# A four-layer graph network: two weight products taken on the summed rows of the edge chunks and not on the node rows

## What was changed

In the edge stages of L1 and L3 the chunk's sums are also taken transposed (two matmuls of 128 columns, with the gathered rows as the weights), ScalarE copies them out of PSUM, two matmuls of 256 columns multiply them with `w_neigh` or `w_l3`, and ScalarE copies the product for the scatter. A matmul with one column of `near` as its weights gives the row that the next chunk carries. The node stages no longer transpose and multiply the sums: `sage` multiplies the loaded row by the reciprocal degree and adds it to the product with `w_self` on VectorE, `gcn` adds it to the node row. Some lags and buffers change with that. The diff, cut to its core:

```diff
+        weight_of = {2: w_neigh, 4: w_l3}
+        turn_of = {2: 0, 4: 1}
...
-            rounds(pool, NC, [(0, gather), (4, scatter)])
+            rounds(pool, NC, [(0, gather), (6 if run in weight_of else 4, scatter)])
...
-            rounds(dve, NC, [(0, columns), (2, weigh), (3, targets)])
+            rounds(dve, NC, [(0, columns), (2, weigh), (4 if run in weight_of else 3, targets)])
...
-            rounds(pe, NC, [(2, add)])
+
+            def add_turned(c, s, t):
+                q = turn_of[run]
+                pe.wait_ge(near_made.sem, near_made.at(c, run=run))
+                pe.wait_ge(carried.sem, carried.at(c, run=run))
+                if started(c, 2):
+                    pe.wait_ge(featured.sem, featured.at(c - 2, run=q))
+                nc.tensor.matmul(bank[s % 2][0:1, 0:w], near[:, s, 0:1], got[:, s, 0:w], start=True, stop=True)
+                for h in range(2):
+                    last = nc.tensor.matmul(bank[2 + s % 2][:, h * P:(h + 1) * P], got[:, s, h * P:(h + 1) * P],
+                                            near[:, s, :], start=True, stop=True)
+                last.then_inc(summed.sem, 1)
+
+            def project(c, s, t):
+                q = turn_of[run]
+                pe.wait_ge(featured.sem, featured.at(c, run=q))
+                if started(c, 2):
+                    pe.wait_ge(copied.sem, copied.at(c - 2, run=run))
+                for h in range(2):
+                    last = nc.tensor.matmul(bank[4 + s % 2][:, 0:D], feat[1][:, s % 2, h, 0:P],
+                                            weight_of[run][:, h, :], start=h == 0, stop=h == 1)
+                last.then_inc(projected.sem, 1)
+            if run in weight_of:
+                rounds(pe, NC, [(2, add_turned), (3, project)])
+            else:
+                rounds(pe, NC, [(2, add)])
...
-            rounds(act, NC, [(2, carry), (3, collect)])
+
+            def features(c, s, t):
+                q = turn_of[run]
+                act.wait_ge(summed.sem, summed.at(c, run=run))
+                if started(c, 2):
+                    act.wait_ge(projected.sem, projected.at(c - 2, run=q))
+                nc.scalar.activation(feat[1][:, s % 2, :, 0:P],
+                                     bank[2 + s % 2][:, 0:D].rearrange("p (h n) -> p h n", h=2),
+                                     ACT.Copy).then_inc(featured.sem, 1)
+
+            def collect_projected(c, s, t):
+                q = turn_of[run]
+                act.wait_ge(projected.sem, projected.at(c, run=q))
+                if started(c) or run:
+                    act.wait_ge(scattered[s], landed(run, t) - 16)
+                nc.scalar.activation(done[:, s, 0:D], bank[4 + s % 2][:, 0:D], ACT.Copy).then_inc(copied.sem, 1)
+            if run in weight_of:
+                rounds(act, NC, [(2, carry), (3, features), (4, collect_projected)])
+            else:
+                rounds(act, NC, [(2, carry), (3, collect)])
...
-            def mean(g, s, t):
-                dve.wait_ge(loaded[s], loads(2, t))
-                if started(g, 2):
-                    dve.wait_ge(c_up.sem, c_up.at(g - 2))
-                for j in range(J):
-                    last = v.tensor_scalar(mix[:, s % 2, j, :], ring_s[:, s, j, 0:D], rdeg[:, bass.ds(g, 1), j],
-                                           None, ALU.mult)
-                last.then_inc(c_mean.sem, 1)
-
             def residual(g, s, t, k):
                 z = ring_z[:, s, :, :]
                 if k == 0:
+                    dve.wait_ge(loaded[s], loads(2, t))
                     dve.wait_ge(c_mul.sem, c_mul.at(g))
                     if started(g, 2):
                         dve.wait_ge(c_out.sem, c_out.at(g - 2))
-                    v.tensor_tensor(z, psum2(MUL[s % 2]), row2(b1_row), ALU.add).then_inc(c_res.sem, 1)
+                    for j in range(J):
+                        last = v.scalar_tensor_tensor(z[:, j, :], ring_s[:, s, j, 0:D], rdeg[:, bass.ds(g, 1), j],
+                                                      psum2(MUL[s % 2])[:, j, :], ALU.mult, ALU.add)
+                    last.then_inc(c_res.sem, 1)
                 elif k == 1:
                     dve.wait_ge(c_res.sem, c_res.at(g, 1))
+                    v.tensor_tensor(z, z, row2(b1_row), ALU.add).then_inc(c_res.sem, 1)
+                elif k == 2:
+                    dve.wait_ge(c_res.sem, c_res.at(g, 2))
                     v.scalar_tensor_tensor(flat(z), flat(z), 0.0, flat(ring_a[:, s, :, :]), ALU.max, ALU.add
                                            ).then_inc(c_res.sem, 1)
                 else:
-                    if k == 2:
-                        dve.wait_ge(c_res.sem, c_res.at(g, 2))
-                    norm_stats(dve, c_norm, g, s, z, k - 2)
+                    if k == 3:
+                        dve.wait_ge(c_res.sem, c_res.at(g, 3))
+                    norm_stats(dve, c_norm, g, s, z, k - 3)
...
-            rounds(dve, NG, [(6, scores_out), ((3, 2), refine_and_residual), (0, mean)])
+            rounds(dve, NG, [(6, scores_out), ((3, 2), refine_and_residual)])
...
             def up_(g, s, t):
                 pe.wait_ge(loaded[s], loads(2, t))
-                if started(g, 1):
-                    pe.wait_ge(c_feat.sem, c_feat.at(g - 1))
-                turn_rows(ring_a[:, s, :, :], bank[2]).then_inc(c_up.sem, 1)
-                pe.wait_ge(c_mean.sem, c_mean.at(g))
-                turn_rows(mix[:, s % 2, :, :], bank[3]).then_inc(c_up.sem, 1)
+                if started(g, 2):
+                    pe.wait_ge(c_feat.sem, c_feat.at(g - 2))
+                turn_rows(ring_a[:, s, :, :], bank[2 + s % 2]).then_inc(c_up.sem, 1)
 
             def mul(g, s, t):
                 pe.wait_ge(c_feat.sem, c_feat.at(g))
                 if started(g, 2):
                     pe.wait_ge(c_res.sem, c_res.at(g - 2, 1))
-                times(bank[MUL[s % 2]], [(feat[0][:, s % 2, :, :], w_self), (feat[1][:, s % 2, :, :], w_neigh)]
-                      ).then_inc(c_mul.sem, 1)
+                times(bank[MUL[s % 2]], [(feat[0][:, s % 2, :, :], w_self)]).then_inc(c_mul.sem, 1)
...
             def copy(g, s, t):
-                for k in range(2):
-                    act.wait_ge(c_up.sem, c_up.at(g, k + 1))
-                    if started(g, 2) and k == 0:
-                        act.wait_ge(c_mul.sem, c_mul.at(g - 2))
-                    a.activation(feat[k][:, s % 2, :, :].rearrange("p h n -> p (h n)"), bank[2 + k][:, :],
-                                 ACT.Copy).then_inc(c_feat.sem, 1)
+                act.wait_ge(c_up.sem, c_up.at(g))
+                if started(g, 2):
+                    act.wait_ge(c_mul.sem, c_mul.at(g - 2))
+                a.activation(feat[0][:, s % 2, :, :].rearrange("p h n -> p (h n)"), bank[2 + s % 2][:, :],
+                             ACT.Copy).then_inc(c_feat.sem, 1)
...
-                    dve.wait_ge(e_mul.sem, e_mul.at(g))
                     dve.wait_ge(e_plus.sem, e_plus.at(g))
                     if started(g):
                         dve.wait_ge(e_out.sem, e_out.at(g - U))
-                    v.tensor_tensor(z, psum2(4 + s % 2), ring_a[:, s, :, :], ALU.add).then_inc(e_res.sem, 1)
+                    v.tensor_tensor(z, ring_s[:, s, :, 0:D], ring_a[:, s, :, :], ALU.add).then_inc(e_res.sem, 1)
...
-            rounds(dve, NG, [((4, 2), refine_and_residual)])
+            rounds(dve, NG, [((3, 1), refine_and_residual)])
...
-        def gcn_pe(pe):
-            def up_(g, s, t):
-                pe.wait_ge(loaded[s], loads(4, t))
-                if started(g, 2):
-                    pe.wait_ge(e_feat.sem, e_feat.at(g - 2))
-                turn_rows(ring_s[:, s, :, 0:D], bank[2 + s % 2]).then_inc(e_up.sem, 1)
-
-            def mul(g, s, t):
-                pe.wait_ge(e_feat.sem, e_feat.at(g))
-                if started(g, 2):
-                    pe.wait_ge(e_res.sem, e_res.at(g - 2))
-                times(bank[4 + s % 2], [(feat[0][:, s % 2, :, :], w_l3)]).then_inc(e_mul.sem, 1)
-            rounds(pe, NG, [(0, up_), (1, mul)])
...
-            def copy(g, s, t):
-                act.wait_ge(e_up.sem, e_up.at(g))
-                if started(g, 2):
-                    act.wait_ge(e_mul.sem, e_mul.at(g - 2))
-                nc.scalar.activation(feat[0][:, s % 2, :, :].rearrange("p h n -> p (h n)"), bank[2 + s % 2][:, :],
-                                     ACT.Copy).then_inc(e_feat.sem, 1)
...
-            rounds(act, NG, [(0, copy), (2, roots), (4, result)])
+            rounds(act, NG, [(2, roots), (4, result)])
```

More of the change, by code:

```diff
@@ L756, in gnn_program @@
         summed = Count(sem("summed"), 1, NC)
+        featured = Count(sem("featured"), 1, NC)
+        projected = Count(sem("projected"), 1, NC)
         copied = Count(sem("copied"), 1, NC)
@@ L1382, in sgc_act @@
             rounds(act, NG, [(6, result), (4, roots), (2, expo), (0, copy)])
-        c_mean = Count(sem("c_mean"))
-        c_up = Count(sem("c_up"), 2)
-        c_feat = Count(sem("c_feat"), 2)
```

(15 more changed lines are left out.)

## What the kernel has to compute

```python
edge_index = jnp.stack([src, dst])
x = _layernorm(x + L0(x, edge_index))                # two hops of normalised sums, x W^T + b, log_softmax
x = _layernorm(x + L1(x, src, dst))
x = _layernorm(x + L2(x, edge_index))                # attention with 8 heads, layernorm, two-layer MLP
x = _layernorm(x + L3(x, edge_index, edge_weight))

def L1(x, W_self, W_neigh, b, edge_src, edge_dst):   # third edge stage of the kernel
    agg = segment_sum(x[edge_src], edge_dst, num_segments=n)
    h_neigh = agg / jnp.maximum(deg, 1.0)[:, None]
    return jax.nn.relu(x @ W_self + h_neigh @ W_neigh + b)

def L3(x, edge_index, edge_weight, weight, bias):    # last edge stage of the kernel
    row, col = edge_index
    msgs = (x @ weight)[col] * edge_weight[:, None]
    return segment_sum(msgs, row, num_segments=n) + bias
```

## The kernel as it stood

| | us |
|---|---|
| median of 3 runs (lowest to highest) | 10349.25 (10331.04 to 10365.34) |
| span of the profiled execution, from the first to the last instruction | 10383.5 |
| TensorE matmul busy in it | 6297.8 (61%) |
| VectorE busy | 6321.8 (61%) |
| ScalarE busy | 4385.9 (42%) |
| GpSimd busy | 4630.5 (45%) |
| mean granted TensorE clock | 0.744 |

### Profiler output for the unedited kernel

One profiled execution on the slowest core, in us unless ns is written; L12 is line 12 of the kernel. 1 busy time (PEld: TensorE's weight loads), 2 busy tenths in 40 slices (PEclk: granted clock), 3 DMA queues, 4 the chain that ended last, 5 costly groups with the idle time before them and its releaser, 6 DMA issues. The chain is left out here.

```text
span 10383.5 us, 176330 instructions
## 1 busy us (share of the span) xinstructions
PE 6297.8 (61%) x28306; PEld 4357.4 (42%) x28306; DVE 6321.8 (61%) x23764; ACT 4385.9 (42%) x12150; POOL 4630.5 (45%) x4982
## 2 busy tenths in 40 slices
PE   7757653320245655449999963664466666664577
PEld 3343431110013444129999953541244444431365
DVE  7897982224324998214444433333699999962498
ACT  7666631114323677224444420122344444422366
POOL 0160537770375233770000037437755555547644
PEclk8795985555556899559999975555688888875699
DMA  9500001129624787224444420012333333312488
GB/s 395 224 0 0 0 6 59 59 74 381 235 88 143 226 259 222 88 91 143 144 146 145 144 76 6 4 42 91 107 123 122 122 121 121 121 65 88 135 263 255
DMA packets 805674, 1333.25 MB, mean 128 GB/s; under 512 B 161654, under 2 KB 372971, under 8 KB 786676
## 3 DMA queue, kind: packets, MB, share of 16 engines
q1 hardware_dynamic: 690292, 1094.81, 31.6%
q0 software_dynamic: 115200, 236.78, 7.4%
HBM read 760.13 MB, written 601.58 MB: 131 GB/s over the span
## 5 line engine op out<-in xcount | busy, mean ns | idle before, releaser
L847 PE MATMUL bank<-got,near 128*128 128x256 f32 (+1 forms) x2000 | 1217.7, 713 | 2135.3 <-DVE near L820 840.9
L847 PEld LDWEIGHTS bank<-got,near 128*128 128x128 f32 x2000 | 500.9, 311 | 2850.7 <-issue 1465.1
L862 ACT ACTIVATE got<-bank 1x256 f32<-1x256 f32 (+1 forms) x995 | 373.4, 375 | 2242.0 <-DMA got<-x,from_at 782.9
L904 POOL DMA_INDIRECT a_got<-a,a_from x400 | 398.5, 996 | 1578.8 <-SPq L1120 1457.3
L835 DVE COPY to_at<-at 128x1 int32 (+1 forms) x1000 | 175.9, 176 | 1035.7 <-DMA sums<-done,to_at 704.9
L1176 ACT ACTIVATE ring_o<-ring_z,norm 128x256 f32<-128x256 f32 x1176 | 637.9, 590 | 197.6 <-DVE norm L1168 197.6
L792 POOL DMA_INDIRECT sums<-done,to_at x600 | 610.8, 1018 | 183.3 <-issue 174.5
L1194 PE MATMUL bank<-w_m,hid 128*128 128x256 f32 x1568 | 564.4, 523 | 188.6 <-ACT hid L1762 188.4
L1184 PE MATMUL bank<-ident,mix 128*128 128x128 f32 x2352 | 387.6, 290 | 451.6 <-ACT mix L1176 441.8
L1194 PE MATMUL bank<-w0t,feat 128*128 128x256 f32 x1568 | 422.9, 417 | 326.1 <-ACT feat L1362 325.1
L593 PE MATMUL bank<-hot_col,hot_row 128*128 128x196 bf16 (+1 forms) x4312 | 436.1, 250 | 298.9 <-DVE hot_row L426 298.9
(11 more groups left out here) (279 smaller groups left out, 19066.3 us busy)
## 6 DMA issues: line engine op xcount, KB each, us to landing
ring_s<-sums SPq DMA_DIRECT2D x588, 256.0 KB, 4.2
x<-ring_o SPq DMA_DIRECT2D x588, 256.0 KB, 3.3
ring_a<-x SPq DMA_DIRECT2D x588, 256.0 KB, 2.8
ring_a<-in_x_dram SPq DMA_DIRECT2D x390, 256.0 KB, 3.9
sums_gat<-zero_row SPq DMA_DIRECT2D x49, 1088.0 KB, 19.3
ring_s<-sums_gat SPq DMA_DIRECT2D x196, 272.0 KB, 2.6
sums<-zero_row SPq DMA_DIRECT2D x49, 1024.0 KB, 19.6
sums_src<-zero_row SPq DMA_DIRECT2D x49, 1024.0 KB, 19.6
```

The source lines that it names most:

```text
L847: nc.tensor.matmul(bank[s % 2][:, 0:w], near[:, s, :], got[:, s, 0:w], start=True, stop=True).then_inc(summed.sem, 1)
L862: nc.scalar.activation(got[0:1, s, 0:w], bank[(s - 1) % 2][0:1, 0:w], ACT.Copy).then_inc(carried.sem, 1)
L904: nc.gpsimd.indirect_dma_start(a_got[:, s, k, :], None, a16, bass.IndirectOffsetOnAxis(ap=a_from[:, s, k:k + 1], axis=0), bounds_check=N - ...
```

## Forecast, written ahead of the run

It took TensorE to bound the L1 node stage, VectorE the last node stage and GpSimd's issues the edge stages: 10349 - 395 - 10 + 60 = 10004, rounded to 10005 us, range 9890 to 10210.

## Timing with the edit

The edit saved 3.8% of the run time.

The changed kernel takes 9972.10 us, the median of 4 runs (9946.90 to 9998.18), against 10341.89 us for the kernel before (10331.04 to 10365.34). The ratio is 0.9624, with a 95% interval of 0.9587 to 0.9662: some 370 us faster. The forecast was 10005 us.

The account below looks back on a forecast made before the run.

Parts of the forecast that it names:

- The second limit: L1 node stage: VectorE's 4.3 us busy per group plus some 0.7 through ScalarE's roots, near 5.1 us; 5.3 taken.
- the slower case that was named: Edge stages: clock stays at half, 4.5 us a chunk costs 740 us against the 395, about 10690 us; slower 0.08.
- allowance of 0.15 us a chunk: Edge stages: mostly full clock, 0.1 to 0.4 us more per chunk expected, 400 x 0.15 = 60 us lost.
- The step that failed: Last node stage, bound by VectorE: the addition keeps its size and TensorE's work is off the path; 0 to 20 us gained.

## Review

### Why the prediction was right

The forecast was a gain of some 340 us, to 10005 us; measured were 9972.10 us against 10341.89, a gain of 370. The sign, the place of the gain and its mechanism held; three sizes were off, and one of them had the wrong sign. By stage the forecast was a gain of 345 us and the traces show 392: 28 us more in the L1 node stage, 51 less lost in the edge stages, and 32 worse in the last node stage. That the last miss took back part of the other two is luck.

**The main cause: fewer TensorE records in the L1 node stage, which TensorE bounds.** The forecast read the stage as TensorE-bound, because it was busy for 200 of 200 us at a granted clock of 1.00 while VectorE was busy for half of that. It took away 30% of 7.3 us a group, and rounded 5.1 up to 5.3 us, since VectorE's chain seemed to come as close: a gain of 395 us. Measured were 5.17 us a group, and the stage with the step behind it went from 2234.7 to 1811.3 us, a gain of 423. Two runs show that TensorE still sets the end. With eight product records put back into each group and nothing else, the group took 6.89 us and the stage 338 us more. With VectorE's bias addition of 0.69 us left out, the stage took only 6.6 us less, and VectorE waited 0.6 us longer per group instead.

**The second limit was put too near.** The forecast gave VectorE 4.3 us of work a group, and 0.7 us for its chain through the two steps in which ScalarE takes the roots for the normalisation, and so took 5.3 us and not 5.1. Its own terms come to less: of 3.6 us busy, two scalings and one addition go (1.39 us) and two fused additions and one addition come (1.39 to 1.49 us), which is 3.6 to 3.7 us. Measured were 148 of 200 us busy, 3.8 us a group (the fused additions took 477 ns each, not 350 to 400), and 0.85 us of waiting for the roots. That made the forecast 28 us too small here.

**The edge stages paid almost nothing, where 60 us were forecast.** A chunk went from two TensorE records to ten, and its period stayed at 2.65 us, since GpSimd's two indirect DMA issues, 1.02 us each with 0.3 us before each, set it. The forecast had that, and also that the clock decides: at full clock the ten records took 2.1 us of the 2.65 (the forecast was 1.7 to 2.4); at half clock two records took 1.2 us, so four times their columns would take 4.8, an estimate, and not fit. In both edge stages the granted clock was 1.00 (2.4 GHz) with TensorE busy for 158 of 200 us; in the same L3 edge stage with only the L1 half of the change, which leaves that stage as it was, it was 0.50 (1.2 GHz) with 90 us busy. So the added work brought the clock that hides it, and the slower case that was named (4.5 us a chunk at half clock, 740 us lost) did not come. The forecast read the clock off two stretches, with TensorE 63% busy at 0.85 and 79% busy at 1.00. That the edge stages followed them was in part luck: in the node stage of L0, which it did not read, the kernel before had 1.00 with TensorE busy for 118 of 200 us. Its allowance of 0.15 us a chunk was too careful. What is left is 4 us a stage, and it lies at the stage's ends: over 160 chunks in the middle of the L1 edge stage the period was 2.654 us before and 2.656 after, while from the last gather to the end of the last scatter it took 7.6 us before and 10.1 after. The scatter now runs six chunks behind the gather and not four, which fits, but that lag was not tried by itself.

**The last node stage was forecast to gain 0 to 20 us and lost 22.** The step that failed was that VectorE's addition keeps its size when its input from PSUM becomes one from SBUF. With GpSimd's addition of the bias row left out it does: 692 ns with the changed operands, against 687 before. Beside GpSimd's addition it took 755 ns on the average, and the stage 626.3 us instead of 604.0. The mean hides two cases: before, none of the 196 additions took more than 0.69 us, and after, 16 took 1.66 to 1.80 us, each beside a GpSimd addition, 16 us in all; GpSimd's own additions that began while VectorE's was running rose from 1.27 to 1.57 us. In the whole stage VectorE's held-up time went from 143 to 190 us, while the stage took 22 us longer. With GpSimd's addition left out, VectorE's products of two columns fell from 300 to 480 ns to 131 to 161, and the stage to 461.1 us; with VectorE's old lags put back it stayed at 624.3 us. So the loss is not the lags', and the stage is bound by VectorE held up beside GpSimd; it was held up before the change too, and the forecast read that time as work.

The Trainium skill's page "SBUF — State Buffer", section "Who interferes with whom", says that a VectorE instruction with two SBUF inputs contends with a GpSimd instruction that reads SBUF, and that one with at most one SBUF input does not, outside the modes that use two ports. The trace agrees: the addition with one input in PSUM took 687 ns beside GpSimd, the one with both in SBUF 755. One row is left open: VectorE's scaling of two columns, with one input in SBUF, took 268 ns beside GpSimd's addition and 169 without it, and no run shows which mode it was in. What was not tried is the new stage with the sums brought in through PSUM, so that all 22 us come from this one operand is likely and not shown.

**The two halves.** The L1 half alone took 9947.75 us, the L3 half alone was slower than the kernel before (10376.61 us against 10338.53, ratio 1.0032, 1.0010 to 1.0054). TensorE's work in the last node stage lay off the path (busy for 159 of 200 us, with VectorE at 185), so taking it away bought nothing, and its replacement cost a little.

### What to carry to other kernels

Moving work from an engine that bounds one stage into a stage where another engine sets the period can be free, if the period has room for it at the clock that the moved work itself brings; compare the summed time of that engine's records with the period first. Move it only from stages where that engine binds: the same move from a stage that VectorE bounds lost time. Before a PSUM operand of VectorE is turned into an SBUF operand, look whether GpSimd works at the same time, and read instructions that are several times longer than elsewhere for their size as held up, not as busy: a stage that looks bound by VectorE may be bound by the engine that holds it up.

### What the runs showed of the hardware

The node stage of L0, whose code no kernel here changed, took 814 to 950 us, and its rate went with the clock that TensorE was granted in it. Busy time by stretch in it, with product records put back (814.5 us) and with the bias addition left out (949.8 us):

```profile
3600.00:3800.00 200.00, 118.04 (x590) 96.33 (x591) 193.65 (x742) 156.82 (x494) 67.31 (x50) 1.00 0.86 259
```

```profile
3600.00:3800.00 200.00, 126.27 (x498) 99.82 (x499) 185.32 (x624) 132.95 (x417) 54.02 (x42) 0.85 0.71 218
```

The same code with the same data sizes goes at two rates here: with full clock throughout (1.00, 2.4 GHz) TensorE makes 590 records in 200 us, and with a mean of 0.85, full clock for a part of the time and 1.2 GHz for the rest, 498. In all eight executions the clock falls to 1.2 GHz again and again from the stage's start up to some moment, and then no more until its last 11 us; the later that moment, the longer the stage: 47 us from its start in the shortest (814.5 us), 337 in the kernel before (861.7), 846 in the longest (949.8). That alone moves a whole time by more than 100 us. Whether the clock sets the rate or follows it, and what ends the lower one, was not tried and stays open. The second surprise is how much GpSimd's one addition costs the last stage: 626.3 us with it, 461.1 without. There the DMA engines show a busy share of 1.01 and VectorE is busy for 182 of 200 us; which of them sets the time then was not tried:

```profile
9500.00:9700.00 200.00, 0.00 (x0) 0.00 (x0) 181.85 (x872) 124.06 (x351) 0.00 (x0) 0.50 1.01 343
```
